# A three-layer interaction network on one core: order of the first loads, unsplit products of chunk 1, and the final weighted sum

**Profile.** One profiled execution on the slowest core, in us unless ns is written; L12 is line 12 of the kernel. 1 busy time (PEld: TensorE's weight loads), 2 busy tenths in 40 slices (PEclk: granted clock), 3 DMA queues, 4 the chain that ended last, 5 costly groups with the idle time before them and its releaser, 6 DMA issues.

```text
span 500.0 us, 6726 instructions
## 1 busy us (share of the span) xinstructions
PE 481.5 (96%) x2462; PEld 311.0 (62%) x2462; DVE 442.6 (89%) x328; ACT 314.0 (63%) x402; POOL 347.0 (69%) x149
## 2 busy tenths in 40 slices
PE   6799789999999999999999999999999999999998
PEld 2243345677676667667666766766676776766764
DVE  1396999999999999999999999999999899997874
ACT  1234558596676859667675957767594866758340
POOL 0003377887969888796979878796987879698600
PEclk9899999999999999999999999999999999999999
DMA  8999885563636365453646556364555535051000
GB/s 201 242 252 255 212 244 184 162 197 106 201 111 210 120 186 183 131 193 99 218 109 172 184 153 191 97 219 118 158 173 172 189 106 172 0 169 44 0 1 0
DMA packets 24668, 76.67 MB, mean 153 GB/s; under 512 B 4347, under 2 KB 6332, under 8 KB 22588
## 3 DMA queue, kind: packets, MB, share of 16 engines
q1 hardware_dynamic: 23108, 75.38, 51.3%
q10 hardware_dynamic: 1528, 0.87, 0.8%
HBM read 76.23 MB, written 0.00 MB: 152 GB/s over the span
## 4 chain that ended last, share of the span: by engine, by line
PE 86%; issue 4%; SPq 3%; POOL 2%; ACT 2%; DMA 2%; DVE 1%; DVEq 0%; POOLq 0%; ACTq 0%
PE acc L643 26%; PE acc L593 17%; PE acc L622 13%; PE acc L624 13%; PE acc L623 12%; PE acc L620 4%; POOL z_lo L419 2%; DMA fields<-xf 2%; SPq L218 1%; ACT z_hi L436 1%; SPq L194 1%; ACT prev L454 1%; DVE z L296 0%; SPq L209 0%; ACT prev L447 0%
## 5 line engine op out<-in xcount | busy, mean ns | idle before, releaser
L419 POOL TENSOR_TENSOR z_lo<-z,z_hi 128x1024 fp32r<-128x1024 f32 x144 | 341.2, 2393 | 92.5 <-ACT z_hi L436 92.1
L296 DVE TENSOR_TENSOR z<-prev,fields 128x1024 f32<-128x1024 f32 (+2 forms) x224 | 366.2, 1674 | 37.1 <-ACT prev L448 15.3
L436 ACT CAST z_hi<-z 128x1024 fp32r<-128x1024 f32 x144 | 151.0, 1048 | 76.1 <-PE acc L624 43.0
L643 PE MATMUL acc<-z,w_sb 128*64 128x256 f32 x1280 | 141.5, 381 | 0.0
L622 PE MATMUL acc<-z_hi,w_hi 128*128 128x512 f32 x288 | 121.7, 423 | 4.2 <-POOL z_lo L419 3.6
L643 PEld LDWEIGHTS acc<-z,w_sb 128*64 128x64 f32 x1280 | 90.7, 137 | 49.3 <-issue 5.4
L624 PE MATMUL acc<-z_hi,w_lo 128*128 128x512 f32 x288 | 113.5, 394 | 0.0
L623 PE MATMUL acc<-z_lo,w_hi 128*128 128x512 f32 x288 | 113.0, 392 | 0.0
L593 PE MATMUL acc<-z,w_sb 120*128 120x512 f32 x224 | 100.8, 601 | 6.1 <-DVE z L287 6.1
L454 ACT ACTIVATE prev<-acc,bias_sb 32x512 f32<-32x512 f32 x128 | 82.5, 644 | 2.5
L593 PEld LDWEIGHTS acc<-z,w_sb 120*128 120x128 f32 x224 | 42.8, 192 | 56.0 <-issue 54.9
(11 more groups left out here) (33 smaller groups left out, 51.4 us busy)
## 6 DMA issues: line engine op xcount, KB each, us to landing
shifted<-xs SPq DMA_DIRECT2D x48, 384.0 KB
fields<-xf SPq DMA_DIRECT2D x32, 512.0 KB, 5.4
fields<-xf SPq DMA_DIRECT2D x16, 1024.0 KB, 5.3
fields<-xf SPq DMA_DIRECT2D x32, 256.0 KB, 6.7
shifted<-xs SPq DMA_DIRECT2D x48, 96.0 KB
own<-xs SPq DMA_DIRECT2D x16, 192.0 KB
shifted<-xs SPq DMA_DIRECT2D x16, 192.0 KB
own<-xs SPq DMA_DIRECT2D x16, 48.0 KB
```

The lines of the kernel that those rows point to most:

```text
L296: return nc.vector.tensor_tensor(z.rearrange("p (t n) -> p t n", n=CHUNK), prev[:, None, :].to_broadcast([128, b - a, CHUNK]), slot[:, at ...
L419: nc.gpsimd.tensor_tensor(z1_lo[:, slot, :], z1[:, slot, :], z1_hi[:, slot, :].bitcast(fp32), ALU.subtract).then_inc(z1_lo_made, 1)
L436: nc.scalar.copy(z1_hi[:, n % RING1, :], z1[:, n % RING1, :]).then_inc(z1_hi_made, 1)
L643: last = nc.tensor.matmul(acc[H * h:H * (h + 1), :], w2_sb[:, j * H:(j + 1) * H], z2[:, at:at + HALF], start=g == 0 and t == a, stop=g == ...
```

**Starting point.**

| what | before |
|---|---|
| time, median of 3 (lowest to highest) | 503.26 us (502.67 to 505.16) |
| profiled execution, its own time | 501.84 us |
| its span | 500.0 us |
| TensorE matmul busy | 481.5 us (96%) |
| TensorE weight loads | 311.0 us (62%) |
| VectorE | 442.6 us (89%) |
| GpSimd | 347.0 us (69%) |
| ScalarE | 314.0 us (63%) |
| DMA bytes | 76.67 MB, mean 153 GB/s |

**Reference program.**

```python
def reference(x, w0, b0, w1, b1, w2, b2, wl):      # x: (512, 40, 16)
    prev, direct = x, []
    for w, b in ((w0, b0), (w1, b1), (w2, b2)):    # w0: (128, 40*40); w1, w2: (128, 64*40)
        wr = w.reshape(128, prev.shape[1], 40)
        out = relu(einsum('bhd,bmd,ohm->bod', prev, x, wr) + b[None, :, None])
        prev = out[:, :64]
        direct.append(out[:, 64:])
    feat = concatenate(direct, axis=1).sum(-1)     # (512, 192)
    return feat @ wl.T                             # (512, 1)
```

**Patch.**

- SyncE issues layer 0's weights, pair by pair, each ahead of the same pair of `shifted`. ScalarE issues the first part of layer 1's weights, once the second pair of `shifted` is there.
- Layer 2's weights come in two steps, each with a semaphore, and TensorE works piece 0 of layer 2 of chunk 0 in turn 0, between the first half of layer 1 of chunk 1 and layer 0 of chunk 2.
- Splits 6 and 8 of chunk 1 are whole too. VectorE makes three splits of chunk 1 ahead of `product2(0, 0)`, and the order of turn 0 is another.
- The result of the first 480 samples is weighted on VectorE into `y_parts`, in four operations, and TensorE sums it over the partitions with one product with ones; ScalarE copies it. The last 32 samples stay as they were.

The diff, with the declarations of new tiles and semaphores left out:

```diff
@@ -48,7 +48,7 @@
 PIECES = 4
 
 
-WHOLE = {0: tuple(range(SPLITS)), 1: (0, 1, 2, 3), CHUNKS - 1: (5, 8)}
+WHOLE = {0: tuple(range(SPLITS)), 1: (0, 1, 2, 3, 6, 8), CHUNKS - 1: (5, 8)}
 
 BY_PARTS = 2
 WARM_UPS, WARM_UPS_LATER = 4, 3
@@ -117,7 +119,7 @@
 
         w0_here = [sem(f"w0_here{k}") for k in range(PAIRS)]
         w1_here = [[sem(f"w1_here{h}_{r}") for r in range(2)] for h in range(2)]
-        w2_here = sem("w2_here")
+        w2_here = [sem(f"w2_here{i}") for i in range(2)]
         small_here = sem("small_here")
         w0_summed = sem("w0_summed")
         w1_hi_made = sem("w1_hi_made")
@@ -200,6 +206,11 @@
 
         @block.sync
         def _(sp):
+            def load_w0(k):
+                a, b = pair(k)
+                sp.dma_start(w0_sb[:, a * O:b * O], w0a[:, a * O:b * O]).then_inc(w0_here[k], 16)
+                sp.dma_start(w0b_raw[:, a * O:b * O], w0b[:, a * O:b * O]).then_inc(w0_here[k], 16)
+
             def load_own(q):
                 if q >= 1:
                     sp.wait_ge(own_in_psum, q)
@@ -240,8 +251,8 @@
 
             load_own(0)
             for k in range(PAIRS):
+                load_w0(k)
                 load_shifted(0, k)
-            load_weights(sp, w1_raw, w1, O, w1_here[0][0], 0, 0)
             load_fields(0, 0)
             load_weights(sp, w1_raw, w1, O, w1_here[0][1], 0, 1)
             load_weights(sp, w1_raw, w1, O, w1_here[1][0], 1, 0)
@@ -251,15 +262,16 @@
             for k in range(PAIRS):
                 load_shifted(1, k)
             load_fields(1, 0)
+            load_weights(sp, w2_sb, w2, H, w2_here[0], 0, 0)
             load_own(2)
             load_shifted(2, 0)
             load_shifted(2, 1)
             load_fields(1, 1)
             load_shifted(2, 2)
             load_shifted(2, 3)
-            for h in range(2):
-                for r in range(2):
-                    load_weights(sp, w2_sb, w2, H, w2_here, h, r)
+            load_weights(sp, w2_sb, w2, H, w2_here[1], 0, 1)
+            for r in range(2):
+                load_weights(sp, w2_sb, w2, H, w2_here[1], 1, r)
             for c in range(CHUNKS):
                 if c + 3 < CHUNKS:
                     load_own(c + 3)
@@ -268,9 +280,9 @@
                 if c + 2 < CHUNKS:
                     load_fields(c + 2, 0)
                     load_fields(c + 2, 1)
-            sp.wait_ge(y_copied, 1)
+            sp.wait_ge(y_most_copied, 1)
             sp.dma_start(out[:, 0:B - CB], y_sb[:, 0:B - CB]).then_inc(y_stored, 16)
-            sp.wait_ge(y_copied, 2)
+            sp.wait_ge(y_last_copied, 1)
             sp.dma_start(out[:, B - CB:B], y_sb[:, B - CB:B]).then_inc(y_stored, 16)
             sp.wait_ge(y_stored, 32)
 
@@ -354,22 +366,27 @@
                         product1(c + 2, s)
 
                 def p2(g):
-                    if c < CHUNKS and (c, g) != (0, 0):
+                    if c < CHUNKS:
                         product2(c, g)
 
-                p1(2)
-                if c > 0:
+                if c == 0:
+                    p1(3)
+                    p1(4)
                     p0(0)
                     p0(1)
-                p1(3)
-                p1(4)
-                if c == 0:
+                    p1(5)
+                    p2(1)
+                    p0(2)
+                else:
+                    p1(2)
                     p0(0)
                     p0(1)
-                p2(0)
-                p1(5)
-                p0(2)
-                p2(1)
+                    p1(3)
+                    p1(4)
+                    p2(0)
+                    p1(5)
+                    p0(2)
+                    p2(1)
                 p0(3)
                 p1(6)
                 p1(7)
@@ -377,14 +394,18 @@
                     sum01(c)
                 p1(8)
                 p1(9)
-                if c >= 1:
+                if c == LAST:
+                    p2(2)
+                if 1 <= c:
                     sum2(c - 1)
-                p2(2)
+                if c < LAST:
+                    p2(2)
                 p2(3)
                 p1_next(0)
                 p1_next(1)
 
             nc.vector.memset(direct01[:, :], 0.0).then_inc(zeros_made, 1)
+            nc.vector.memset(ones[:, :], 1.0).then_inc(ones_made, 1)
             for k in range(PAIRS):
                 a, b = pair(k)
                 dve.wait_ge(w0_here[k], 32)
@@ -398,15 +419,32 @@
                 product1(0, s)
             for k in range(PAIRS):
                 product0(1, k)
-            product2(0, 0)
             product1(1, 0)
             product1(1, 1)
-            for c in range(CHUNKS + 1):
+            product1(1, 2)
+            product2(0, 0)
+            for c in range(CHUNKS):
                 turn(c)
-            dve.wait_ge(y_done, 1)
-            nc.vector.tensor_copy(y_sb[:, 0:B - CB], y_most).then_inc(y_copied, 1)
-            dve.wait_ge(y_done, 2)
-            nc.vector.tensor_copy(y_sb[:, B - CB:B], y_last).then_inc(y_copied, 1)
+
+            dve.wait_ge(small_here, 64)
+            most = B - CB
+            dve.wait_ge(feat01_done, CHUNKS + 1)
+            nc.vector.tensor_scalar(y_parts[:, :], feat01[:, 0:most], wl_sb[:, 0:1], None,
+                                    ALU.mult).then_inc(y_parts_made, 1)
+            dve.wait_ge(y_parts_made, 1)
+            nc.vector.scalar_tensor_tensor(y_parts[:, :], feat01[:, CB:B], wl_sb[:, 1:2], y_parts[:, :],
+                                           ALU.mult, ALU.add).then_inc(y_parts_made, 1)
+            dve.wait_ge(y_parts_made, 2)
+            dve.wait_ge(feat2_done, LAST)
+            for h in range(2):
+                rows = slice(H * h, H * (h + 1))
+                of = y_parts[rows, :].rearrange("p (q h b) -> p q h b", h=2, b=CB // 2)[:, :, h, :]
+                nc.vector.scalar_tensor_tensor(
+                    of, feat2[rows, 0:LAST * CB // 2].rearrange("p (q b) -> p q b", b=CB // 2),
+                    wl_sb[rows, 2 + 3 * h:3 + 3 * h], of, ALU.mult, ALU.add).then_inc(y_parts_made, 1)
+            sum2(LAST)
+            dve.wait_ge(y_last_done, 1)
+            nc.vector.tensor_copy(y_sb[:, B - CB:B], y_last).then_inc(y_last_copied, 1)
 
         @block.gpsimd
         def _(pool):
@@ -552,20 +590,13 @@
                     side_b0(c + 2, 2)
                     side_b0(c + 2, 3)
 
-            def load_w0(k):
-                a, b = pair(k)
-                act.dma_start(w0_sb[:, a * O:b * O], w0a[:, a * O:b * O]).then_inc(w0_here[k], 16)
-                act.dma_start(w0b_raw[:, a * O:b * O], w0b[:, a * O:b * O]).then_inc(w0_here[k], 16)
-
-            load_w0(0)
             act.dma_start(bias_sb[:], bias).then_inc(small_here, 16)
             act.dma_start(wl_sb[:, 0:3], wl).then_inc(small_here, 16)
-            own_to_psum(0)
-            load_w0(1)
-            load_w0(2)
-            load_w0(3)
             act.dma_start(wl_sb[H:O, 3:6], wl[0:H, :]).then_inc(small_here, 16)
             act.dma_start(wl_sb[0:H, 3:6], wl[H:O, :]).then_inc(small_here, 16)
+            own_to_psum(0)
+            act.wait_ge(shifted_here[1], 16 * len(ROWS0))
+            load_weights(act, w1_raw, w1, O, w1_here[0][0], 0, 0)
             act.wait_ge(small_here, 64)
             evacuate0(0)
             for h in range(2):
@@ -578,6 +609,8 @@
             own_to_psum(2)
             for c in range(CHUNKS + 1):
                 turn(c)
+            act.wait_ge(y_most_done, 1)
+            nc.scalar.copy(y_sb[:, 0:B - CB], y_most).then_inc(y_most_copied, 1)
 
         @block.tensor
         def _(pe):
@@ -635,6 +668,10 @@
                         pe.wait_ge(prev0_made[1], CHUNKS)
                 elif g == 0 and q >= 1:
                     pe.wait_ge(direct2_out, q)
+                if n == 0:
+                    pe.wait_ge(w2_here[0], 16 * weight_loads(0, 0))
+                if n == 1:
+                    pe.wait_ge(w2_here[1], 16 * (weight_loads(0, 1) + weight_loads(1, 0) + weight_loads(1, 1)))
                 pe.wait_ge(z2_made, n + 1)
                 for t in range(a, b):
                     j = r * TX + t
@@ -647,11 +684,13 @@
 
             def turn(c):
                 if c >= 1:
-                    for g in range(PIECES):
+                    for g in range(int(c == 1), PIECES):
                         sums2(c - 1, g)
                 if c + 1 < CHUNKS:
                     for s in range(SIDE):
                         sums1(c + 1, s)
+                if c == 0:
+                    sums2(0, 0)
                 if c + 2 < CHUNKS:
                     for k in range(PAIRS):
                         sums0(c + 2, k)
@@ -671,22 +710,19 @@
             for k in range(PAIRS):
                 sums0(1, k)
             for c in range(CHUNKS + 1):
-                if c == 1:
-                    pe.wait_ge(w2_here, 16 * sum(weight_loads(h, r) for h in range(2) for r in range(2)))
                 turn(c)
 
+            pe.wait_ge(ones_made, 1)
+            pe.wait_ge(y_parts_made, 4)
```

(27 more changed lines are left out.)

**Forecast.** The prediction took TensorE to set the time, busy 481.5 of 500.0 us. Start 0.7, turn 0 zero and tail 1.7 sum to 2.4 us off 503.26, so 500.8 us, range 498.6 to 503.2.

**Effect.** The edit cost 0.99% of the run time.

The changed kernel took 508.62 us (median, 507.49 to 508.99) beside 504.11 us for the kernel before in the same comparison: ratio 1.0099, 95% interval 1.0068 to 1.0129. The ratio and its interval are those on record for the comparison; the quotient of these two medians is 1.0089, well within the interval. The changed kernel is about 5 us slower. The forecast was 500.8 us with a range of 498.6 to 503.2.

What follows compares the result with a forecast made beforehand.

Steps and rivals of the forecast that it cites:

- turn 0: net zero: Turn 0: new TensorE waits and the cost of whole splits balance the waits that go, net zero.
- the new waits of TensorE within turn 0: Turn 0: TensorE runs dry about 1.6 us ahead of the fourth split and 3 us ahead of the fifth.
- the waits there that go: Turn 0: waits around GpSimd's split parts, some 5 us by the timeline, mostly go.
- The start: Load-bound start: layer 0 ends some 3 us earlier but only waits for the fields; 0.7 us of gain.
- premise that the fields would be issued no sooner: Start: eight issues of layer 0's weights replace eight of layer 1's ahead of the fields transfer, so it is issued no sooner.
- slower case: Layer 1 of chunk 2: VectorE 3.4 us behind, TensorE loses 4 us, idle gap costs clock: 505.8 us; chance of slower 0.06.
- The end: Tail: the last copy and store come about 1.7 us sooner, as three of four long products leave TensorE.

**Why the prediction was wrong.**

The forecast was 500.8 us, from 0.7 us at the start, nothing in turn 0 and 1.7 us at the end. The changed kernel took 508.6 us.

**Main cause.** Ahead of turn 0 VectorE makes `product2(0, 0)` (3.36 us) behind three splits of chunk 1 instead of in idle time ahead of them, and everything behind it on VectorE slips. With this one statement moved back the kernel took 504.8 us, 3.7 us less than the changed kernel by the ratios to the kernel before, and 3.1 us less up to layer 1 of chunk 2 by the traces. The path to TensorE is long, and its links are read from the traces and the program: `product0(2, 3)` frees the buffer that SyncE's queue waits for ahead of the fields of chunk 2, the fields are issued 19.58 us behind the first product of chunk 1 instead of 15.54, VectorE's first product of chunk 2 then stands 1.71 us idle for them, and 12.05 us behind its start ScalarE has written chunk 1's states, for which TensorE waits ahead of layer 1 of chunk 2 (the gate). Those last 12 us were the same, 12.04 to 12.06, in all eight kernels that were traced. The step of the prediction that failed is "turn 0: net zero". It weighed the new waits of TensorE within turn 0 (1.6 and 3 us) against the waits there that go (some 5 us, where the trace before has 3.6 us of waits for GpSimd). As an account of TensorE in turn 0 it came out nearly right: a wait of 2.74 us for GpSimd stood where 3 us were forecast, and from its first layer 1 product of chunk 1 to its arrival ahead of layer 1 of chunk 2 TensorE took 35.62 us instead of 35.01, though sixteen of its matmuls ran partly at the lower clock in the changed kernel (8.55 us instead of 7.10). But the time isn't kept by TensorE there. It is kept by this gate one turn later, which in the kernel before opened with TensorE waiting 0.60 us for it. A wait of 0.60 us that is the last one on such a chain means no slack: 4.04 us later at the issue of the fields, 3.1 of them from the moved product, came through as 3.7 us at TensorE.

**The start.** The prediction gave it 0.7 us of gain, and saw that layer 0 would end earlier (by some 3 us; it was 1.4) and only wait. Its premise that the fields would be issued no sooner held: the fields were issued at 14.13 us and landed 10.57 us later, at 24.70, against 24.43 before, with the DMA share at 1.0 in both. The Trainium skill, "DMA: Bandwidth & Descriptors", section "Issuing engines are not separate DMA queues", says that transfers issued by different engines share the same 16 DMA engines and interleave; the traces agree: with eight transfers of layer 1's weights moved to another engine's queue, VectorE's first product on the fields started at 24.28 to 25.19 us in five traces, and at 24.52 to 25.69 us in the three with the loads of before. What the sum left out is the clock. Layer 0 ended earlier and the fields landed as late as before, so TensorE was idle for 3.38 us instead of 1.72, and it came back at 1.2 GHz: 19.05 instead of 17.41 us for layer 1 of chunk 0. With four more dummy products over the gap and nothing else changed, layer 1 of chunk 0 took 17.33 us and the kernel 505.9 us. With the first loads as they were it took 506.1 us. So the start lost 1.9 us by the traces, and 2.4 to 2.8 us by the times of these two kernels beside 508.5, where a gain of 0.7 us was forecast. This is the second step that failed. The prediction named clock only as a part of its slower case.

**The clock behind the new wait.** TensorE's 3.7 us wait ahead of layer 1 of chunk 2 was followed by 1.2 GHz as well, and the half layer behind it took 8.58 us instead of 6.98. With four dummy products in this wait it took 6.99 us and the kernel 506.3 us. No term of the sum had this. Over whole executions the granted clock averaged 0.991 in 31 executions of the kernel before and 0.986 in 4 of the changed one. The Trainium skill, "TensorE: Matmul & The Clock Gate", section "HAM oscillation — how this bites in real kernels", describes just this: waits between bursts of matmuls put the clock back to the lower level, and each burst then starts slow. The traces here agree, with 1.6 us for each of the two falls that counted in the changed kernel.

**The end.** 1.7 us were forecast; the traces have 1.66 us (5.04 to 3.38 us from the first product of the final sum to the end of the span), and the new sum alone on the kernel before gave 1.1 to 1.4 us in the time, with an interval that just holds no difference. By the traces this step was right.

**The slower case.** The prediction priced it at 505.8 us and named VectorE 3.4 us behind, layer 1 of chunk 2 fed 4 us late, and clock lost in the gap ahead of the fields. These are the mechanisms that came about. It was given 6 chances in 100 without a reason, although the 0.60 us wait at the gate in the trace before leaves a late feed no slack, and its price lacked the clock behind the second wait.

**The sum.** By the traces 0.3 (fields) + 1.6 (clock at the start) + 3.7 (gate) + 1.7 (behind the gate, 1.6 of it clock) - 1.7 (end) = 5.6 us, with unrounded terms the 5.7 us between the spans. The moved product, the longer gap at the start and the long wait were then mended in one kernel, with the product moved back and dummy products over both gaps: the time was 502.3 us, 1.4 us under the kernel before. Not tried by themselves were the two more whole splits and the layer 2 piece moved into turn 0. The second part of the order, `product2(0, 1)` ahead of `product0(2, 2)`, is read from the traces alone, at up to 0.94 us.

**What to carry to other kernels.**

When an operation moves on an engine that looks off the critical path, follow what its delay holds back: the buffer it frees, the transfer queued behind that buffer, the product that needs the transfer, the engine whose program has that product ahead of something else. The last small wait at a stage border (0.60 us here) shows which chain has no slack, and a shift on that chain comes through nearly in full (3.7 of 4.04 us here) even if the waits nearby balance. Making a stage end earlier while its successor still waits for a transfer lengthens an idle gap, and on TensorE the gap can then be paid for again in clock (1.6 us here). Dummy products over it took that cost away in both places where they were tried.

**What the runs showed of the hardware.**

The eight traces have ten idle gaps of TensorE of 3.3 to 4.2 us, and all were followed by 1.2 GHz, at about 1.6 us each where it was worked out. A gap of 1.72 us was followed by full clock. In between it went either way: gaps of 2.29 us (a granted clock of 0.54 over the next 3.5 us) and of 3.02 us were followed by the lower level, gaps of 3.16 and 3.22 us were not. A gap of 2.75 us was followed by full clock in the profiled execution of the kernel before and by a granted clock of 0.63 over 8.3 us in the same place of the kernel with the new final sum alone, where sixteen matmuls took 10.11 us instead of 7.10. The Trainium skill, "TensorE: Matmul & The Clock Gate", section "What's actually happening", says that the monitor behind the clock runs freely, not in step with the kernel, and that one kernel differs from run to run by it; these two traces agree. The kernel before ranged from 502.04 to 505.94 us over 31 executions; how much of that is clock was not separated. So a clock of 1.00 in one profile is no evidence that a gap is harmless.
